# The last batch's second normalisation by halves, its output projection two blocks sooner, and all expert outputs added by VectorE

### Which function is being tuned?

```python
xn = layernorm(x)
# attention branch
x1 = xn + linear_attention(layernorm(xn) * g1 + be1) @ out_w + out_b
h = gelu((layernorm(x1) * g2 + be2) @ w1 + b1)        # 128 -> 512
attn = x1 + h @ w2 + b2                               # 512 -> 128
# expert branch: two of eight experts for each token
weights, sel = top_k(xn @ gate_w, 2); weights = softmax(weights)
y[e] = swiglu(xn @ dense_1_w[e] + b) @ dense_2_w[e] + b
ffn = sum over k of weights[k] * y[sel[k]]
out = x + attn + ffn
```

### What was edited?

For the last batch alone, normalisation, Newton steps and application go half by half; VectorE's split of the first half's transposes and the second residual addition of batch 6 stand between. TensorE does the output projection after two of four up blocks, and the second half's transposes behind the first half's down projection, whose second half gets bank 4. GpSimd's sums are gone: VectorE adds both outputs of all eight batches in step 7, ahead of batch 7's residual additions. Stores of batches 0 and 1 are issued behind the last loads.

```diff
         yc = [t_.rearrange("p (c d) -> p c d", d=D)
               for t_ in (aT_all[:, :], xn_rows[:, :, :].rearrange("p c w -> p (c w)")[:, 0:NT * D])]
 
-        PAIRS = range(2, 6)
+        LAST = NBATCH - 1
         UP_BANKS = ((5, 7, 6, 7), (6, 7, 6, 7))
         LISTS = 2 * NT
+
+        def down_bank(b, h):
+
+            return 4 if (b, h) == (NBATCH - 1, 1) else 5
 
         def list_count(q, n):
 
...
             def store(b):
                 sp.wait_ge(s("sum_done"), b + 1)
                 sp.dma_start(out_v[:, b], x_all[:, b * TPB:(b + 1) * TPB, :]).then_inc(s("out_dma"), 16)
-            for b in range(2):
-                store(b)
+            sp.wait_ge(s("x1_ready"), NG - 1)
+            load_y(0, LAST)
             sp.wait_ge(s("x1_ready"), NG)
-            for k in range(2):
-                load_y(k, NBATCH - 1)
-            for b in range(2, NBATCH - 1):
+            load_y(1, LAST)
+            for b in range(NBATCH - 1):
                 store(b)
             for h in range(2):
                 sp.wait_ge(s("res_done"), NG - 1 + h)
...
                         yo[:, n % RY, t, :], None, bounds_check=2 * TOKENS - 1, oob_is_err=False)\
                         .then_inc(back_dma[q], 16)
 
-            def sum_y(b):
-                for k in range(2):
-                    pool.wait_ge(y_in[k][b], 16)
-                y0 = yc[0][:, b * TPB:(b + 1) * TPB, :]
-                g.tensor_tensor(y0, y0, yc[1][:, b * TPB:(b + 1) * TPB, :], ALU.add).then_inc(s("pair_done"), 1)
-            for b in PAIRS:
-                sum_y(b)
-
         @block.scalar
         def _(act):
             a = nc.scalar
             def act_step(b, ff, att, proj, more, split):
                 if ff:
                     gelus(b, 0)
+                if b == LAST:
+                    evac_b(b, 1)
                 if proj:
                     for h in range(2):
                         high_a(b + 2, h)
...
                     evac_b(b + 1, 0)
                 if proj:
                     elu_k(b + 2, 1)
-                if att:
+                if att and b + 1 != LAST:
                     evac_b(b + 1, 1)
 
-            def after_attention(b):
-                for h in range(2):
-                    gi = 2 * b + h
-                    dve.wait_ge(s("o_done"), gi + 1)
...
+            def after_attention(b, h):
+                gi = 2 * b + h
+                dve.wait_ge(s("o_done"), gi + 1)
+                if h == 0 and b < POOLN:
+                    dve.wait_ge(s("xn_pool"), b + 1)
...
+                for t in range(GT):
+                    last = v.bn_stats(stats2[:, h * GT + t, :], x1[:, h, t, :])
                 last.then_inc(s("st2"), 1)
...
-                v.tensor_tensor(xs_, xs_, banks[:, 5, :], ALU.add).then_inc(s("res_done"), 1)
...
-                nl(v.tensor_scalar(newt[:, 1, :].bitcast(I32), newt_i[:, :], -1.0, float(0x5F3759DF),
+                v.tensor_tensor(xs_, xs_, banks[:, down_bank(b, h), :], ALU.add).then_inc(s("res_done"), 1)
+
+            steps = [0]
+
+            def nl(ins):
+                steps[0] += 1
+                ins.then_inc(s("newton"), 1)
+                dve.wait_ge(s("newton"), steps[0])
+
+            def roots2(cs, between):
+
+                va = newt[:, 0, cs]
+                nl(v.tensor_scalar(va, mv2[:, 1, cs], LN_EPS, None, ALU.add))
+                nl(v.tensor_scalar(newt_i[:, cs], va.bitcast(I32), 1, None, ALU.arith_shift_right))
+                nl(v.tensor_scalar(newt[:, 1, cs].bitcast(I32), newt_i[:, cs], -1.0, float(0x5F3759DF),
                                    ALU.mult, ALU.add))
                 cur = 1
                 for it in range(3):
-                    if it == 1 and ff:
+                    if it == 1:
+                        between()
+                    y = newt[:, cur, cs]
+                    nxt = 3 - cur
+                    nl(v.tensor_tensor(newt[:, 3, cs], y, y, ALU.mult))
+                    nl(v.scalar_tensor_tensor(newt[:, 4, cs], newt[:, 3, cs], -0.5, va, ALU.mult, ALU.mult))
+                    nl(v.scalar_tensor_tensor(newt[:, nxt, cs], newt[:, 4, cs], 1.5, y, ALU.add, ALU.mult))
+                    cur = nxt
+                return cur
+
+            def apply_norm(b, h, cur):
+                free_wait(dve, s("bt_done"), 2 * b + h - 1)
+                for t in range(GT):
+                    i = h * GT + t
+                    last = v.tensor_scalar(bb[:, h, t, :], x1[:, h, t, :], mv2[:, 0, i:i + 1],
+                                           newt[:, cur, i:i + 1], ALU.subtract, ALU.mult)
+                last.then_inc(s("bb_ready"), 1)
+
+            def second_norm(b, ff):
+                after_attention(b, 0)
+                after_attention(b, 1)
+                dve.wait_ge(s("st2"), 2 * b + 2)
+                mean_var(stats2, mv2[:, 0, :], mv2[:, 1, :], "mv2")
+                cur = roots2(slice(0, TPB), lambda: add_ff(b - 1, 1) if ff else None)
+                for h in range(2):
+                    apply_norm(b, h, cur)
+
+            def last_norm(b):
+                for h in range(2):
+                    cs = slice(h * GT, (h + 1) * GT)
+                    after_attention(b, h)
+                    if h == 1:
+                        split_b(b, 0)
+                    dve.wait_ge(s("st2"), 2 * b + h + 1)
+                    mean_var(stats2[:, cs], mv2[:, 0, cs], mv2[:, 1, cs], "mv2")
+                    cur = roots2(cs, lambda: None)
+                    apply_norm(b, h, cur)
+                    if h == 0:
                         add_ff(b - 1, 1)
-                    y = newt[:, cur, :]
-                    nxt = 3 - cur
-                    nl(v.tensor_tensor(newt[:, 3, :], y, y, ALU.mult))
-                    nl(v.scalar_tensor_tensor(newt[:, 4, :], newt[:, 3, :], -0.5, va, ALU.mult, ALU.mult))
-                    nl(v.scalar_tensor_tensor(newt[:, nxt, :], newt[:, 4, :], 1.5, y, ALU.add, ALU.mult))
-                    cur = nxt
-                assert k[0] == N
-                for h in range(2):
-                    free_wait(dve, s("bt_done"), 2 * b + h - 1)
-                    for t in range(GT):
-                        i = h * GT + t
-                        last = v.tensor_scalar(bb[:, h, t, :], x1[:, h, t, :], mv2[:, 0, i:i + 1],
-                                               newt[:, cur, i:i + 1], ALU.subtract, ALU.mult)
-                    last.then_inc(s("bb_ready"), 1)
 
             def split_b(b, h):
                 gi = 2 * b + h
             def add_y(b, after):
                 dve.wait_ge(*after)
                 xb = x_all[:, b * TPB:(b + 1) * TPB, :]
-                if b in PAIRS:
-                    dve.wait_ge(s("pair_done"), b - PAIRS[0] + 1)
-                    v.tensor_tensor(xb, xb, yc[0][:, b * TPB:(b + 1) * TPB, :], ALU.add).then_inc(s("sum_done"), 1)
-                    return
                 halves[0] += 1
                 dve.wait_ge(y_in[0][b], 16)
                 v.tensor_tensor(xb, xb, yc[0][:, b * TPB:(b + 1) * TPB, :], ALU.add).then_inc(s("half_sum"), 1)
...
                 if att:
                     for h in range(2):
                         divide(b + 1, h)
-                if b == NBATCH - 1:
-                    for y in range(2, b):
-                        add_y(y, (s("res_done"), 2 * y + 2))
-                    add_y(b, (s("x1_added"), b + 1))
+                if b == LAST:
+                    for y in range(NBATCH):
+                        add_y(y, (s("x1_added"), y + 1) if y == b else (s("res_done"), 2 * y + 2))
                     dve.wait_ge(s("sum_done"), NBATCH)
                 if more:
                     more()
                 if ff:
                     add_ff(b, 0)
                 if b == MID:
-                    for y in range(2):
-                        add_y(y, (s("res_done"), 2 * y + 2))
                     for q in range(4):
                         dve.wait_ge(back_dma[q], 16 * ((NM - q // 2 + 1) // 2))
                 if proj:
                     for h in range(2):
                         split_a(b + 2, h)
-                if att:
-                    after_attention(b + 1)
+                if att and b + 1 == LAST:
+                    last_norm(b + 1)
+                elif att:
                     second_norm(b + 1, ff)
                 elif ff:
                     add_ff(b, 1)
...
                 if proj:
                     feature_q(b + 2, 0)
                     feature_q(b + 2, 1)
-                if att:
+                if att and b + 1 != LAST:
                     split_b(b + 1, 0)
                 if proj:
                     for h in range(2):
...
                 if b == 0:
                     pe.wait_ge(s("slots_ready"), 1)
                     pe.wait_ge(s("bv_saved"), 1)
-                free_wait(pe, s("gelu_done"), 2 * b * NF)
+                free_wait(pe, s("gelu_done"), 2 * b * NF + (NF - 1 if (b, h) == (LAST, 1) else 0))
                 for t in range(GT):
```

(34 more changed lines are left out.)

### What does the profiler show before the change?

The page is one execution under the profiler, slowest core; times in us unless marked ns, Lnnn a source line. Parts: engine busy times, 40 slices in busy tenths (PEclk is TensorE's granted clock), DMA queues, the critical chain, the costliest instruction groups (busy, mean ns, idle before and its releaser), DMA issues. The chain is left out here.

```text
span 522.3 us, 11682 instructions
## 1 busy us (share of the span) xinstructions
PE 467.0 (89%) x3569; PEld 429.6 (82%) x3586; DVE 394.1 (75%) x957; ACT 326.9 (63%) x744; POOL 354.9 (68%) x349
## 2 busy tenths in 40 slices
PE   2599488899999999999699999999999999999566
PEld 2488377788888888888599999999999999998555
DVE  5984877986959787766677777777787778764984
ACT  2398646775656566566567766777777677773132
POOL 8599577777787777770068778777777786773510
PEclk9999688999999999999799999999999999999969
DMA  7400011111131111214167686777687776824964
GB/s 248 148 3 1 6 53 52 48 53 53 58 125 53 49 56 52 72 53 135 51 175 225 190 251 194 241 204 240 201 247 204 231 224 193 251 90 149 399 248 173
DMA packets 47192, 74.42 MB, mean 142 GB/s; under 512 B 9197, under 2 KB 29561, under 8 KB 47130
## 3 DMA queue, kind: packets, MB, share of 16 engines
q1 hardware_dynamic: 38490, 56.62, 35.4%
q0 software_dynamic: 8640, 17.06, 9.5%
HBM read 51.17 MB, written 23.39 MB: 143 GB/s over the span
## 5 line engine op out<-in xcount | busy, mean ns | idle before, releaser
L406 POOL DMA_INDIRECT expert_rows<-xn_rows,slot_u x128 | 130.1, 1017 | 44.7 <-issue 42.3
L434 POOL DMA_INDIRECT expert_out<-bb,xg_first x48 | 56.1, 1169 | 46.2 <-ACT bb L621 29.2
L1371 PE MATMUL banks<-w_ring,hs 128*128 128x128 f32 x568 | 82.9, 282 | 0.5 <-DVE hs L1073 0.5
L1050 DVE TENSOR_TENSOR w_split<-ew_ring,w_split 128x512 fp32r<-128x512 f32 x71 | 49.1, 693 | 39.8 <-ACT w_split L586 39.6
L1371 PEld LDWEIGHTS banks<-w_ring,hs 128*128 128x128 f32 x568 | 75.3, 193 | 1.6 <-DVE hs L1073 0.7
L1357 PE MATMUL banks<-xT_p,w_split 128*128 128x256 f32 x426 | 72.5, 299 | 0.0
L1347 PE MATMUL banks<-xT_p,w_split 128*128 128x256 f32 x426 | 69.4, 299 | 2.8 <-DVE xT_p L1060 2.8
L434 POOL DMA_INDIRECT expert_out<-bb,ek x48 | 55.8, 1163 | 16.2 <-issue 10.7
L434 POOL DMA_INDIRECT expert_out<-bb,x x46 | 52.9, 1149 | 14.3 <-issue 11.3
L1357 PEld LDWEIGHTS banks<-xT_p,w_split 128*128 128x128 f32 x426 | 62.4, 196 | 0.0
L610 ACT ACTIVATE ysb<-banks,w_ring 128x256 f32<-128x256 f32 x142 | 60.0, 483 | 3.9 <-PE banks L1347 3.7
(11 more groups left out here) (213 smaller groups left out, 924.5 us busy)
## 6 DMA issues: line engine op xcount, KB each, us to landing
ew_ring<-in_ew SPq DMA_DIRECT2D x71, 256.0 KB
w_ring<-in_ew2g SPq DMA_DIRECT2D x71, 129.0 KB
x_all<-in_src SPq DMA_DIRECT2D x8, 512.0 KB, 4.3
aT_all<-expert_out SPq DMA_DIRECT2D x8, 512.0 KB, 9.7
xn_rows<-expert_out SPq DMA_DIRECT2D x8, 512.0 KB, 10.4
out<-x_all SPq DMA_DIRECT2D x7, 512.0 KB, 3.0
xg_first<-expert_rows SPq DMA_DIRECT2D x24, 132.0 KB
ek<-expert_rows SPq DMA_DIRECT2D x24, 132.0 KB
```

The costliest lines, as they stand in the source:

```text
L406: g.indirect_dma_start(xs, bass.IndirectOffsetOnAxis(ap=index, axis=0), src, None)\
L434: g.indirect_dma_start(ye, bass.IndirectOffsetOnAxis(ap=xg[n % RX][:, t, D:D + 1].bitcast(U32), axis=0), yo[:, n % RY, t, :], None, bounds ...
L1050: v.tensor_tensor(w1_split[:, n % RS, 1, :], ew_ring[:, n % RW, :], w1_split[:, n % RS, 0, :], ALU.subtract).then_inc(s("w1_low"), 1)
L1371: mm(banks[:, 6 + n % 2, t * D:(t + 1) * D], hs[:, n % 2, c * MT + t * P:c * MT + (t + 1) * P], w2_ring[:, u, c * D:(c + 1) * D], start=(c ...
```

### How long did it take before?

| | before |
|---|---|
| time, median of 3 runs | 523.38 us (522.61 to 524.26) |
| profiled execution: its own time, span | 524.08 us, 522.3 us |
| granted TensorE clock, mean | 0.967 |
| PE busy | 467.0 us, 89% |
| DVE busy | 394.1 us, 75% |
| ACT busy | 326.9 us, 63% |
| POOL busy | 354.9 us, 68% |
| chain that ended last: PE, DVE | 31%, 5% of the span |

### What was expected?

VectorE was taken to set the end: additions from 504.8 us, plus 19.5 for 16 additions and 1.4 for residual additions, gives 525.7 against 519.9. Growth of 5.8 makes 529.2; likeliest 529.5, range 527.8 to 532.8 us.

### Faster or slower?

Change in run time: +0.9%.

The changed kernel takes 526.45 us (median of 10, 525.89 to 527.46) against 522.61 us (median of 10, 519.77 to 524.26) for the kernel before: a ratio of 1.009 with a 95% interval of 1.007 to 1.011. The two medians lie 3.84 us apart, and the ratio with its interval makes 4.7 us (3.7 to 5.7).

What follows compares the result with a forecast made beforehand.

Steps and rivals of the forecast that it cites:

- GpSimd's sums stretch VectorE's small steps: Last batch's second normalisation: small VectorE steps last as long as a GpSimd sum, 2.35 us against 0.18; the change removes this.
- The projection comes two blocks sooner: Last batch's output projection on TensorE: two blocks (1.64 us) sooner, at about 483.05 instead of 484.93 us.
- the first half's normalisation starts earlier: Last normalisation on VectorE: first half can start at 484.4 instead of 486.2 us and deliver at 490.7.
- VectorE comes to its additions no earlier than before: After the last normalisation: VectorE, idle some 4 us for the second half's transposes, reaches the additions as today, 505.0 us.
- 16 additions take 19.5 us: Kernel end on VectorE: 16 additions of 1.22 us, 19.5 us in all, where there were eight.
- TensorE's gain is slack: Kernel end: TensorE would be done near 511 us, so what it gains is slack.
- The clock falls only perhaps: Blocks ahead of the second half's transposes: should TensorE's clock fall still, up to 3 us more, added to the end.
- two other terms: Way to the additions: first half's split at 494.15 us, then up blocks, down projection, transposes, copy, split; x1 added 504.8.
- The additions could save the kernel only by being faster: Strongest opposing case, final additions: about 0.85 us each, not 1.22, to end at 523.4 us; faster by over 0.3%: chance 0.03.
- the kernel grows by 5.8 us: Kernel end: last residual addition at 525.7 us against 519.9 today, so 5.8 us growth; the store behind stays 2.4 us.
- to 529.2: Whole kernel time with the 5.8 us growth: 529.2 us, ahead of the likeliest case of 529.5.
- the clock's allowance: Whole kernel time: likeliest case put at 529.5 us rather than 529.2, as a clock fall could add up to 3 us.

### Why the change made the kernel slower, and the prediction's sum was too large

The main cause is the order of work on VectorE, which sets the end once GpSimd's sums have come to it. With the last normalisation by halves, the second half's transposes run on TensorE behind the first half's down projection. VectorE stands idle for 5.15 us before it can split them, and 16 additions of expert outputs and two residual additions, 20.56 us, come only then. With four of the additions put into that idle time, and TensorE's clock fallen as in the changed kernel, the kernel took 521.85 us (0.9989 of the kernel before, 0.9960 to 1.0018): the loss was gone.

In what follows, the mark is the start of batch 6's first residual addition on VectorE, the last step before the change acts, and the tail is the time from there to the end of the last residual addition: 39.15 us before, 44.16 us after. With the second half's transposes ahead of the down projection the kernel took 523.54 us (1.0019, 0.9996 to 1.0042), the wait was 1.38 us, and the tail was 3.77 us shorter than in the changed kernel, of which about 1.26 us go to a TensorE clock that had not fallen in that execution.

Two partial versions show which half of the change does it. Only the additions' part, on the kernel before, took 522.02 us, no difference. Small VectorE steps that had waited for GpSimd's sums got their time back, and the additions began 6.1 us sooner. That and VectorE's wait of 4.06 us for TensorE, which went, paid for the 9.8 us of eight more additions. Only the halves and the earlier projection took 525.07 us (1.0067, 1.0037 to 1.0097). The halves took away VectorE's early start: in the full change the additions begin 23.60 us behind the mark, against 18.16 us with the additions' part alone. Of these 5.4 us, 3.3 are the longer wait for the second half. The other 2.1 us were lost ahead of it, in spite of a projection that came 1.85 us sooner, as the small steps of the inverse root are done twice and the first half's split stands between them.

Point by point, as the prediction had it:

- GpSimd's sums stretch VectorE's small steps (2.35 us), and that goes: right. In the changed kernel the like step takes 0.16 us.
- The projection comes two blocks sooner and the first half's normalisation starts earlier: right. TensorE's projection starts 2.30 us behind the mark (4.18 before).
- VectorE comes to its additions no earlier than before, as it waits some 4 us for the second half's transposes: right in kind, and the forecast wait was too small. It measured 5.15 us, and the additions began 23.60 us behind the mark where the prediction had 24.05.
- 16 additions take 19.5 us and both residual additions 1.4 us: 19.28 and 1.28 us.
- TensorE's gain is slack: right. Its last down projection ended at 506.94 us, some 14 us ahead of the end.
- The clock falls only perhaps, and a fall would add to the end: it did fall, to 0.63 and 0.51 in 490 to 494 us, and six up matmuls took 1.26 us more than in an execution at full clock. The additions began no later than forecast only because two other terms were too large: the first half's split ended 12.48 us behind the mark and not 13.40, and without the 1.26 us the way from there to the additions took 9.9 us and not 10.65. That the start came out within 0.45 us was luck in part.
- The additions could save the kernel only by being faster: they kept their 1.22 us each.

The step that failed is the size of the growth, "the kernel grows by 5.8 us", and its carry to the whole, "to 529.2". The growth measures 5.01 us from the mark: 0.45 us less for the start, 0.22 for the additions, 0.12 for the residual additions. It was then put on 523.38 us, the median of three executions, where ten gave 522.61 and thirty beside the experiments 522.12. And 0.3 us were added for the clock, whose fall lay already within the 5.01 us. Of the 3.05 us between 529.5 and the measured 526.45, the base is 0.77, the growth 0.79 and the clock's allowance 0.3. The last 1.2 us is the difference between a tail 5.01 us longer and medians 3.84 us apart; the interval of the ratio, 3.7 to 5.7 us with 4.7 in its middle, holds both, so this part may be scatter alone. The range began at 527.8 us, 4.4 us above the base, and left no room for a base that moves by several us from execution to execution.

The stretch ahead of the mark is the same code, and it took 477.01 to 480.75 us in the six profiled executions, longest in that of the kernel before. The traces show two places where it differs. Batch 0's first residual addition started at 98.13 us before and at 95.82 us after, and at 94.23 to 96.00 us in the four other executions; the later it came, the lower was the granted clock in 60 to 95 us (0.82 at the latest, 0.98 at the earliest). From there to the mark it took 381.19 and 381.96 us in the two executions with a granted clock of 0.86 in 250 to 262 us, and 382.62 to 383.98 us in the four with 0.72 to 0.74. Whether the clock made these stretches longer, or idle time in them lowered the clock, is not shown.

What stays open is why the clock differs between executions, and whether the tail itself scatters: each kernel has one profiled execution. It was also not tried to have both mended orders at once.

### What carries over to other kernels?

When work is moved to the engine that ends last, look first for where that engine will stand idle in its new program order, and put the moved work there: 4.9 us of additions in a wait of 5.15 us cost nothing, and the same additions behind it cost 5 us. Before cutting a step in halves, price the second half: here its small fixed steps were done twice, and its consumer then waited in line behind the first half's long work on another engine. Measure a change at the end of a kernel from a mark shortly before it, and carry it to the whole time with the scatter of many executions of the kernel before, not with three.

### What did the runs show of the hardware?

- A VectorE step on 4 elements per partition with both inputs in SBUF lasts as long as the GpSimd sum beside it: 2.33 us under a sum of 2.35 us, against 0.16 us alone. Steps with one input in PSUM (0.69 us) or with one tensor input (the statistics, 0.22 us each) were not stretched under the same sums in the kernel before, as the lines below show. The Trainium skill, "SBUF — State Buffer", section "SBUF: two separate sides", calls the port pair of VectorE and GpSimd "an exclusive lock, not a bandwidth split", and names VectorE operations with two SBUF inputs against a GpSimd operation that reads SBUF; the traces agree, with these numbers.

```profile
486.89 2.36 POOL L443 TENSOR_TENSOR aT_all<-aT_all,xn_rows 128x1024 f32<-128x1024 f32 x1 [11.15 <-DMA xn_rows<-expert_out]
486.94 0.88 DVE L930 BATCH_NORM_STATS2 stats<-x 128x6 f32<-128x128 f32 x4
487.73 0.68 DVE L926 TENSOR_TENSOR x<-banks,xn_rows 128x512 f32<-128x512 f32 x1
...
493.20 4.81 POOL L443 TENSOR_TENSOR aT_all<-aT_all,xn_rows 128x1024 f32<-128x1024 f32 x2 [1.15 <-DMA xn_rows<-expert_out]
...
495.80 0.69 DVE L938 TENSOR_TENSOR x_all<-x_all,banks 128x512 f32<-128x512 f32 x1
```

- With the same TensorE instructions up to that point, the granted clock fell to 0.63 and 0.51 in 490 to 494 us in one execution (the changed kernel) and stayed at 1.00 in another (with the second half's transposes moved), where this stretch lies 2.5 us later. The six up matmuls took 2.90 and 1.64 us. So the same short idle stretches (0.8 us at a time here) cost the clock in one execution and not in the other, and one profile does not tell. The Trainium skill, "TensorE: Matmul & The Clock Gate", section "What's actually happening", says that throttled is the default and that activity releases it; the fall behind sparse work agrees, the execution without a fall had the same sparse work, and no run here shows what decides between them.
